# Cross attention and a ternary FFN on one core: where the FFN weights are prepared, and matmuls on constants in the first steps

**Profiler page.** The page is one execution under the profiler, slowest core; times in us unless marked ns, Lnnn a source line. Parts: engine busy times, 40 slices in busy tenths (PEclk is TensorE's granted clock), DMA queues, the critical chain, the costliest instruction groups (busy, mean ns, idle before and its releaser), DMA issues.

```text
span 357.2 us, 8856 instructions
## 1 busy us (share of the span) xinstructions
PE 307.9 (86%) x2884; PEld 198.7 (56%) x2884; DVE 252.4 (71%) x605; ACT 241.2 (68%) x519; POOL 171.0 (48%) x158
## 2 busy tenths in 40 slices
PE   3104799799879999999999999999999999999745
PEld 1002255446536666666767666676767575765423
DVE  2303956958967888888888888888887888861322
ACT  3211256538676979797879788888888776779531
POOL 2144633973973646464655556463557330302330
PEclk9999555659998999999999999999999999999995
DMA  4556534223443534444444444544343432001000
GB/s 118 121 192 201 164 92 162 71 52 141 108 141 91 166 106 163 121 153 120 166 112 157 122 164 113 171 119 157 99 158 99 142 88 82 16 18 33 2 23 22
DMA packets 30310, 40.57 MB, mean 114 GB/s; under 512 B 3379, under 2 KB 25667, under 8 KB 27971
## 3 DMA queue, kind: packets, MB, share of 16 engines
q1 hardware_dynamic: 29987, 40.06, 37.0%
q10 hardware_dynamic: 288, 0.07, 0.1%
HBM read 27.07 MB, written 8.39 MB: 99 GB/s over the span
## 4 chain that ended last, share of the span: by engine, by line
PE 67%; DMA 9%; POOL 7%; DVE 5%; ACT 5%; SPq 3%; issue 3%; POOLq 0%; ACTq 0%; DVEq 0%
PE att_ps L979 15%; PE ring_ps L959 15%; PE max_ps L947 14%; PE ring_ps L1030 5%; PE small_ps L1045 5%; DMA k_rows<-spread 3%; PE ring_ps L916 2%; PE small_ps L1011 2%; DMA cin<-in_ctx_in 2%; DMA qk_swap<-qk 2%; PE ring_ps L908 2%; PE ring_ps L922 2%; PE small_ps L988 2%; PE ring_ps L998 2%; SPq L410 2%
## 5 line engine op out<-in xcount | busy, mean ns | idle before, releaser
L764 DVE TENSOR_REDUCE maxima<-max_ps 128x2 f32<-128x512 f32 x256 | 172.8, 686 | 50.4 <-PE max_ps L947 45.9
L602 ACT ACTIVATE probs<-ring_ps 128x512 f32<-128x512 f32 x256 | 150.9, 603 | 48.4 <-PE ring_ps L959 47.9
L947 PE MATMUL max_ps<-k_rows,q_rows 72*128 72x256 bf16 x512 | 106.3, 292 | 24.8 <-DMA k_rows<-spread 16.6
L959 PE MATMUL ring_ps<-q_rows,k_rows 75*128 75x256 bf16 x512 | 102.3, 284 | 1.9 <-DVE by_target L800 0.8
L947 PEld LDWEIGHTS max_ps<-k_rows,q_rows 72*128 72x128 bf16 x512 | 49.7, 103 | 44.6 <-DMA k_rows<-spread 17.8
L979 PE MATMUL att_ps<-probs,values 128*32 128x256 f32 x1024 | 72.9, 405 | 0.0
L959 PEld LDWEIGHTS ring_ps<-q_rows,k_rows 75*128 75x128 bf16 x512 | 44.9, 101 | 36.1 <-issue 17.2
L979 PEld LDWEIGHTS att_ps<-probs,values 128*32 128x32 f32 x1024 | 27.6, 113 | 26.8 <-issue 12.4
L310 POOL TENSOR_TENSOR qk_rot<-qk,cos 128x512 f32<-128x512 f32 x15 | 19.1, 1276 | 47.2 <-ACT qk L549 47.2
L480 POOL TENSOR_TENSOR rstd<-var_eps,minus_half 128x1 f32<-128x1 f32 x32 | 17.3, 550 | 50.0 <-DVE var_eps L710 50.0
L332 POOL TENSOR_TENSOR parts<-rest,parts 128x512 bf16<-128x512 f32 x15 | 17.4, 1161 | 37.5 <-ACT parts L615 37.5
(11 more groups left out here) (84 smaller groups left out, 397.6 us busy)
## 6 DMA issues: line engine op xcount, KB each, us to landing
q_rows<-spread SPq DMA_DIRECT2D x48, 192.0 KB
k_rows<-spread SPq DMA_DIRECT2D x48, 192.0 KB
spread<-parts SPq DMA_DIRECT2D x16, 384.0 KB, 3.0
qk_swap<-qk SPq DMA_DIRECT2D x32, 128.0 KB, 2.3
xin<-in_x SPq DMA_DIRECT2D x16, 128.0 KB, 2.9
cin<-in_ctx_in SPq DMA_DIRECT2D x16, 128.0 KB, 5.6
xres<-in_x SPq DMA_DIRECT2D x16, 128.0 KB, 2.1
out_x<-xout SPq DMA_DIRECT2D x16, 128.0 KB, 1.7
```

The source lines that it names most:

```text
L602: act.activation(probs[:, k, :, :], unit(f"exp{k}").rearrange("p (t s) -> p t s", t=TT), ACT.Exp, scale=SCALE)\
L764: dve.tensor_reduce(maxima[:, :, g], max_ps[:, k % 2, :, :], AX_X, ALU.max, negate=True)\
L947: mm = pe.matmul(max_ps[:, k % 2, t, :], q_rows[0:ROWS, u, g, t * P:(t + 1) * P], k_rows[0:ROWS, u, g, :], start=True, stop=True)
L959: mm = pe.matmul(dst[:, t * T:(t + 1) * T], k_rows[0:MROWS, u, g, t * P:(t + 1) * P], q_rows[0:MROWS, u, g, :], start=True, stop=True)
```

**Old kernel.**

| | before |
|---|---|
| time, median of 3 runs | 355.71 us (354.94 to 357.94) |
| profiled execution: own time, span | 359.06 us, 357.2 us |
| PE busy | 307.9 us (86%) |
| DVE busy | 252.4 us (71%) |
| ACT busy | 241.2 us (68%) |
| POOL busy | 171.0 us (48%) |

**Reference program.**

```python
def ternarize_weight(w):
    abs_mean = jnp.maximum(jnp.mean(jnp.abs(w)), 1e-05)
    thr = 0.7 * abs_mean
    q = jnp.where(w > thr, one, jnp.where(w < -thr, -one, jnp.zeros((), dtype=w.dtype)))
    return w + jax.lax.stop_gradient(q * abs_mean - w)
...
x = x + xattn(_layernorm(x), ctx, Wq, bq, Wk, bk, Wv, bv, Wo, bo)   # softmax(q k^T / sqrt(8)) v
h = jnp.einsum('bsd,hd->bsh', _layernorm(x), ternarize_weight(w_fc))
h = jnp.square(jax.nn.relu(h))
x = x + jnp.einsum('bsh,dh->bsd', h, ternarize_weight(w_proj))
```

**Patch.** The loads of both FFN weights are issued one behind the other ahead of the first swap, with a semaphore each. Their absolute sums are made in step 0 on ScalarE (k = 2 and 14), the totals on TensorE and the thresholds on VectorE in step 1. The ternary form is made on VectorE right behind, in two instructions a weight instead of three on GpSimd. TensorE gets five fp32 matmuls of 512 columns on constants and weights in step 1, behind the wait for the store of the first pair's parts, and in step 2 two bf16 matmuls of 256 columns on a constant after the scores of each head. Their results are not read.

```diff
--- before.py
+++ after.py
@@ -57,6 +57,8 @@
           10: [("raw", 4)], 12: [("max0", 2)], 14: [("back", 4)]}
 UNITS = [unit for k in range(G)
          for unit in [(f"exp{(k - BEHIND) % G}", 4 if k < BEHIND else 3)] + BESIDE.get(k, [])]
+CLOCK_WARM = 5
+CLOCK_HOLD = 2
 FIRST_FULL, LOOP_STEPS = 7, 6
 STEPS = PAIRS + 6
 
@@ -233,14 +235,13 @@
         s_qconst = sem("q_consts_loaded")
         s_angles = sem("angles_loaded")
         s_const = sem("const_loaded")
-        s_wload = sem("ffn_weights_loaded")
+        s_wload = [sem(f"ffn_weights_loaded{i}") for i in range(2)]
         s_fill = sem("constants_filled")
         s_ones = sem("ones_made")
         s_rowones = sem("k_rows_filled")
         s_columns = sem("values_filled")
         s_id16 = sem("ident16_made")
         s_prep = sem("prep_step")
-        s_tern = sem("ternary_step")
         s_wred = sem("weight_sums")
         s_wtot = sem("weight_totals")
 
@@ -367,6 +368,11 @@
             load_x(Count(0, 1))
             load_ctx(Count(0, 1))
 
+            def load_ffn_weights():
+
+                sp.dma_start(wfc[:], wfc_t).then_inc(s_wload[0], 16)
+                sp.dma_start(wproj[:], wproj_t).then_inc(s_wload[1], 16)
+
             def load_late():
 
                 sp.wait_ge(s_fill, 2)
@@ -441,17 +447,16 @@
 
             def step(s):
                 load_x(s.back(-2))
+                if is_first(s):
+                    load_ffn_weights()
                 swap(s)
                 if is_first(s):
                     load_late()
-                    sp.dma_start(wfc[:], wfc_t).then_inc(s_wload, 16)
                 store_maxima(s.back(3), 1)
                 load_residual(s.back(3))
                 load_rows(s.back(1))
                 if not is_first(s):
                     load_ctx(s.back(-1))
-                if isinstance(s.j, int) and s.c == 1:
-                    sp.dma_start(wproj[:], wproj_t).then_inc(s_wload, 16)
                 store_maxima(s.back(2), 0)
                 store_out(s.back(6))
                 store_parts(s)
@@ -490,17 +495,6 @@
                     if not isinstance(n.j, int) or n.c >= 1:
                         pool.wait_ge(s_f2, n.times(1, 0))
                     pool.tensor_tensor(hid_lo[:], hid_sq[:], hid_hi[:], ALU.subtract).then_inc(s_hl, 1)
-
-            def make_ternary(i):
-
-                w, w3 = ((wfc, fc3), (wproj, proj3))[i]
-                flat, flat3 = (t[:].rearrange("p a b -> p (a b)") for t in (w, w3))
-
-                pool.wait_ge(s_prep, 6)
-                pool.tensor_scalar(below[:, i, :], flat, wnthr[:, i:i + 1], None, ALU.is_lt).then_inc(s_tern, 1)
-                pool.tensor_scalar(flat3, flat, wthr[:, i:i + 1], None, ALU.is_gt).then_inc(s_tern, 1)
-                pool.wait_ge(s_tern, 2 + 3 * i)
-                pool.tensor_tensor(flat3, flat3, below[:, i, :], ALU.subtract).then_inc(s_tern, 1)
 
             def step(s):
                 moves = s.real and not is_first(s)
@@ -515,8 +509,6 @@
                     low_part_of(pool, s)
                 if isinstance(s.j, int) and s.c < RING:
                     fill_values(s.c)
-                if isinstance(s.j, int) and s.c in (3, 4):
-                    make_ternary(s.c - 3)
 
             pool.wait_ge(s_fill, 1)
             rstd_of(Count(0, 0), 0, s_ln1, 4, 3, s_pow1, s_n1)
@@ -530,12 +522,11 @@
             act.wait_ge(s_fill, 2)
             act.activation(ones[:], ones16[:, 0:P], ACT.Copy).then_inc(s_ones, 1)
 
-            def weight_sums():
-
-                act.wait_ge(s_wload, 32)
-                for i, w in enumerate((wfc, wproj)):
-                    act.activation(below[:, i, :], w[:].rearrange("p a b -> p (a b)"), ACT.Abs,
-                                   accum_out=wsum[:, i:i + 1]).then_inc(s_wred, 1)
+            def weight_sum(i):
+
+                act.wait_ge(s_wload[i], 16)
+                act.activation(below[:, i, :], (wfc, wproj)[i][:].rearrange("p a b -> p (a b)"), ACT.Abs,
+                               accum_out=wsum[:, i:i + 1]).then_inc(s_wred, 1)
 
             def keep_kq(n):
                 if n.real:
@@ -664,8 +655,8 @@
                     exp(ending if k < BEHIND else attending, (k - BEHIND) % G)
                     if k == 1:
                         keep_kq(s)
-                    if k == 2 and isinstance(s.j, int) and s.c == 3:
-                        weight_sums()
+                    if k in (2, 14) and is_first(s):
+                        weight_sum(k // 14)
                     if k == 4:
                         keep_max(attending, 1)
                     if k == 5:
@@ -836,6 +827,17 @@
                 dve.tensor_scalar(fscale[:, 1:2], fscale[:, 0:1], wmean[:, 1:2], RELU_SCALE ** -2,
                                   ALU.mult, ALU.mult).then_inc(s_prep, 1)
 
+            def make_ternary(i):
+
+                w, w3 = ((wfc, fc3), (wproj, proj3))[i]
+                flat, flat3 = (t[:].rearrange("p a b -> p (a b)") for t in (w, w3))
+
+                dve.wait_ge(s_prep, 6 + 2 * i)
+                dve.tensor_scalar(below[:, i, :], flat, wnthr[:, i:i + 1], None, ALU.is_lt).then_inc(s_prep, 1)
+                dve.wait_ge(s_prep, 7 + 2 * i)
+                dve.scalar_tensor_tensor(out=flat3, in0=flat, scalar=wthr[:, i:i + 1], in1=below[:, i, :],
+                                         op0=ALU.is_gt, op1=ALU.subtract).then_inc(s_prep, 1)
+
             def step(s):
                 maxima_of, ending, feeding, leaving = s.back(2), s.back(4), s.back(5), s.back(6)
                 split_max(s.back(3), 1, 0)
@@ -858,12 +860,14 @@
                             hidden_low(leaving)
                         split_max(maxima_of, 0, 2)
                         split_max(maxima_of, 0, 3)
-                        if isinstance(s.j, int) and s.c == 3:
-                            prepare_means()
                     if k == 9:
                         ln1(s.back(-1), 3)
                     if k == 10:
                         ln2(feeding, 4)
+                    if k == 10 and isinstance(s.j, int) and s.c == 1:
+                        prepare_means()
+                        for i in range(2):
+                            make_ternary(i)
                     if k == 11:
                         invert(ending)
                         divide(ending)
@@ -1023,7 +1027,7 @@
                     if h == 0:
                         pe.wait_ge(s_xl, n.times(1, 1))
                         if isinstance(n.j, int) and n.c == 0:
-                            pe.wait_ge(s_tern, 6)
+                            pe.wait_ge(s_prep, 10)
                     dst = unit(f"hid{i}") if h % 4 else claim_unit(f"hid{i}", s)
                     at = (h - 4 * i) * P
                     for m, (t, half) in enumerate((t, half) for half in (x2hi, x2lo) for t in range(TT)):
@@ -1055,11 +1059,27 @@
                 pe.matmul(att_ps[:, 0:2], ones[:], wsum[:], start=True, stop=True)
                 pe.matmul(att_ps[:, 4:5], wo[:], bv[:], start=True, stop=True).then_inc(s_wtot, 1)
 
+            def warm_clock():
+
+                pe.wait_ge(s_wrote[0], 16)
+                for i in range(CLOCK_WARM):
+                    pe.matmul(max_ps[:, 0, :, :].rearrange("p a b -> p (a b)"), ones[:],
+                              wfc[:, 0, 0:2 * T], start=True, stop=True)
+
+            def hold_clock(k):
+
+                if k == 0:
+                    pe.wait_ge(s_prep, 2)
+                for i in range(CLOCK_HOLD):
+                    pe.matmul(att_ps[:, 0:T], ones16[:, 0:P], ones16[:], start=True, stop=True)
+
             def step(s):
                 maxima_of, attending, ending, feeding, leaving = (s.back(d) for d in range(2, 7))
                 for k in range(G):
                     exp_scores(ending if k < BEHIND else attending, (k - BEHIND) % G, s)
                     max_scores(maxima_of, k)
+                    if isinstance(s.j, int) and s.c == 2:
+                        hold_clock(k)
                     if k == 0:
                         make_k(s)
                     if k == 1:
@@ -1076,8 +1096,9 @@
                     if k == 5:
                         hidden(leaving, 2, s)
                         hidden(leaving, 3, s)
-                        if isinstance(s.j, int) and s.c == 3:
+                        if isinstance(s.j, int) and s.c == 1:
                             totals()
+                            warm_clock()
                     if k == 6:
                         hidden(leaving, 4, s)
                     if k == 7:
```

**Forecast.** The prediction took TensorE to bound the kernel once the pipeline is full, at 17.27 us a step. Gains of 12.2 and 1.5 us less about 1 us lost were given as 13 us: 342.5 us, range 336 to 350.

**Outcome.** The edit saved 3.5% of the run time.

The change makes the kernel faster by 3.5% (ratio 0.9646, with a 95% interval of 0.9546 to 0.9746). Beside the kernel before it takes 345.24 us against 356.82 us (medians of 4 runs each; a fourth run of 359.59 us moved the median of before from 355.71). Measured a second time, among the experiments, it takes 345.99 us against 357.42 us, ratio 0.9713 (0.9658 to 0.9768). The medians take in every execution, the ratios only those within 1.5% of the fastest of their kernel, so that a ratio need not be the quotient of two medians.

What follows compares the result with a forecast made beforehand.

Steps and rivals of the forecast that it cites:

- VectorE's tiny subtraction: During GpSimd's first ternary piece, a small VectorE subtraction takes 2.79 us, after which TensorE runs out of work.
- GpSimd's rotation: Held up on GpSimd by the second ternary piece, behind 3.52 us instructions; TensorE runs out of work after it.
- Half clock and GpSimd as two sources that add: Between key projections at 45.60 and 109.58 us, TensorE's half clock and GpSimd's ternary work together make the 12.2 us excess.
- 12.2 us excess: Three steps between key projections at 45.60 and 109.58 us, 21.3 us on average, take 12.2 us more than three full ones.
- The constant matmuls bring the clock up and hold it: On TensorE, they should raise the clock before the first rows, and those of step 2 should hold it.
- If the clock falls again, only the GpSimd part of 7 to 8 us stays: Fallback case: with TensorE's clock low again, the saving is only what GpSimd's ternary work cost, 7 to 8 us.
- Steps 3 to 5 at the full pace, 12.2 us: Main term: 12.2 us come back if these three steps run at the full step of 17.27 us.
- 1.5 us from faster projections in step 2: Gain term: faster projections in that step give another 1.5 us.
- 1 us lost where VectorE starts late: Loss term: VectorE's new ternary work may reach 1 to 2 us into the first maxima; about 1 us lost.
- The start, nothing in sum: Weights ahead of the swap land it 1 to 2 us later; the parts' store gets about 2 us back.

**Why the prediction was right, and where its parts were off.**

The forecast was 342.5 us, faster by over 1%; 345.24 us was measured (ratio 0.9646), inside its range of 336 to 350. Steps are counted from 0 here; the first scores for the maxima are made in step 2, and the weights part means the change without its matmuls on constants. Full pace is a granted clock of 1.00 (2.4 GHz), half pace one of 0.50 (1.2 GHz).

**Main cause.** The ternary form of the FFN weights left GpSimd in steps 3 and 4. With the constant matmuls left out of the change, the kernel takes 350.52 us (ratio 0.9786, interval 0.9709 to 0.9863; a first measurement gave 0.9755). With loads, sums and thresholds equally early but the ternary instructions back on GpSimd at the end of steps 3 and 4 it takes 357.13 us (1.0014, interval 0.997 to 1.0057), the time of the kernel before. So taking these six instructions from there is the whole of the weights part, 7.6 to 8.8 us (2.14% of 357.42, 2.45% of 358.18), of the 10 to 13 us that the change saves. Engine and moment changed together: no run has the ternary form on GpSimd at an earlier time.

**How GpSimd cost it.** The prediction named VectorE's tiny subtraction (2.79 us) and GpSimd's rotation, held up behind the ternary work. Both are in the traces. Put back on GpSimd, the second piece stretches two subtractions to 2.61 and 2.79 us, and TensorE waits 2.46 us. Behind the first piece the harm comes through what follows the rotation on GpSimd: VectorE waits 2.49 us for a norm step there, and TensorE 1.59 us for maxima and 0.71 us more (2.50, 1.59 and 0.84 us in the kernel before, behind the second piece). TensorE's waits for maxima in steps 3 to 5 add up to 5.8 us with the ternary form back on GpSimd, 5.2 us in the kernel before and 1.1 us in the changed one. How much each of the two ways costs was not measured by a run.

What the prediction missed is that half clock follows such waits. In the kernel before, TensorE comes up to full pace at 68 us, stands for 2.21 us behind the first piece and runs at half pace from 71.7 to 81.9 us. With the ternary form back on GpSimd it is at half pace from 80.8 to 84 and from 91 to 97.6 us, each time some 1 us after a wait; the weights part alone, in the same rounds, keeps the full pace from 60.5 to 110 us. In a slower execution of the weights part (357.53 us) full pace came only at 71.2 us and was lost for some 3 us behind a wait of 2.09 us for rows, so GpSimd is not needed for it. That the waits bring the clock down is read from the order in these traces, and no run tests it by itself.

**Half clock and GpSimd as two sources that add.** This is where the prediction was least right. It made half clock the first source of a 12.2 us excess and left 7 to 8 us to GpSimd, so 4 to 5 us to the clock. On top of the weights part the constant matmuls are worth 2.6 us by the ratios (0.9713 and 0.9786, intervals that overlap) and 4.5 us by the medians, which leaves 4 to 5 us possible. Alone, on the kernel before, they save nothing by the medians (358.15 and 358.18 us) and 0.6%, about 2 us, by the ratio (0.9941, 0.9889 to 0.9993). The two do not simply add: in that kernel the full pace reached at 37 us was lost at 51 us, when TensorE waited 1.1 us for the sums of the weights, and, back at 62 us, again at 82 us, behind the waits that GpSimd's first piece caused. Part of the half clock also costs too little for these runs to tell: without the two bf16 matmuls per head the granted clock is 0.50 from 36 to 60 us and the kernel still takes 347.28 us (0.9706). What each half of the constant matmuls is worth lies below what these runs resolve; that it is nothing was not shown.

**The constant matmuls bring the clock up and hold it.** Half right. With them the first pairs for the maxima run at full pace (0.39 us in place of 0.61), but the changed kernel has half clock from 36.8 to 39.5 us, while the added matmuls of step 2 run, and from 50.5 to 56.5 us, after the last of them. TensorE's longest wait in the 10 us ahead of this second fall was 0.49 us, so a low clock is not always the mark of a long wait.

**If the clock falls again, only the GpSimd part of 7 to 8 us stays.** Leaving out the constant matmuls gave 7.6 to 8.8 us. The prediction gave no working for its 7 to 8 us, so the agreement counts for little. And the clock did fall again in the changed kernel, which saved 10 to 13 us all the same.

**Steps 3 to 5 at the full pace, 12.2 us.** Mis-sized in the trace: the key projections on either side came from 64.0 us to 47.2 us apart, 16.8 us less, since these steps hold less work than a full one and took 15.5 to 16.1 us, not 17.27. In the medians the total is 11.6 us; the profiled execution of before was above its median, and that of after below. The forecast's nearness to the measured time owes something to luck: this term too small for the traces, the clock's share at best at its upper end, and a sum rounded up (12.2, 1.5 and 1 us lost make 12.7, given as 13).

**1.5 us from faster projections in step 2, 1 us lost where VectorE starts late.** Together 0.5 us to the good; the step went from 14.7 to 14.0 us, 0.7 us. The two were not measured apart, but VectorE was later than forecast: its first maximum came at 33.42 us in place of 30.95, 2.5 us later. The thresholds stand behind a norm step that waits for GpSimd until 25.96 us, so the four ternary instructions, 5.65 us, end at 33.5 us, when the first scores are already there.

**The start, nothing in sum.** Right. The swap of the first pair landed at 13.91 us where it had landed at 10.98, so 2.9 us later (1 to 2 were forecast); the store of the parts took 3.0 us in place of 5.09; the first scores came at 30.59 us in place of 30.30.

**Left open.** How much the five fp32 matmuls ahead of the first rows and the two bf16 ones per head are worth each, and how much of GpSimd's cost came through the stretched subtractions and how much through the late norm. With all but the ternary form early, the trace has the projections of steps 3 and 6 at 59.4 us apart in place of 64.0, though the time is the same as before; 2.4 us of this go at the start and behind step 6, and the other 2.2 us are what the profiled execution of before (359.06 us) lay above its median (356.82 us). So 2 us between two traces say nothing here.

**What to carry to other kernels.**

Look at what a helper engine's long instructions do to the engine on the path, both to the short instructions that run beside them and to the work that waits behind them on the helper: here 9.65 us of elementwise work for each of two weights, on an engine that is busy less than half of the time, cost the kernel over 2%, and the same result took 5.65 us for both weights on the other engine, in a stretch where that one had little to do. A low granted clock in a stretch can follow a stall rather than be a cause of its own; take the stall out first, and then measure what matmuls on constants still add. Leave one part in its old place while the rest of a change stays (here the ternary form alone): that told the ternary form from the early loads and sums, which leaving out the constant matmuls could not.

**What the runs showed of the hardware.**

- A VectorE subtraction with two inputs of 16 columns took 1.75 to 2.96 us beside a GpSimd `tensor_scalar` of 1280 columns, and 0.17 us without one; a reduction of 16 columns in the same stretch took 0.15 us. Whenever it had begun, it ended 0.41 to 0.43 us before the GpSimd instruction did (nine cases in three kernels). The Trainium skill has this in "SBUF — State Buffer", section "Who interferes with whom": a VectorE instruction with two SBUF inputs contends with a GpSimd instruction that reads SBUF, the shared port pair is an exclusive lock, and `tensor_reduce` never contends on this chip. The traces agree.
- It goes the other way as well: GpSimd's subtraction for the second pair's low parts took 1.53 us in place of 1.15 while VectorE's ternary instructions ran, and the first scalar_tensor_tensor, beside it, took 2.32 us where the second took 1.55. The figures are the same in all six kernels with the ternary form on VectorE.
- The same comparison of 1280 columns took 3.52 us on GpSimd and 0.89 us on VectorE.
- The granted clock shows 1.00 until its first change in the trace, even where matmuls run at half pace: with the weights part alone it reads 1.00 from 45 to 62 us, while the pairs of the maxima take 0.53 to 0.64 us until 58 us and 0.38 after 60 us. In that stretch the durations tell the clock, the column does not.
- In the kernel before, a wait of 2.21 us at 69.5 us, just after the clock had come up, was followed by half pace for 10 us. Waits of 0.85 us there (at 91 us) and of 1.29 us at 66 us, with the ternary form back on GpSimd, were followed by no fall.
